# Attention denominators computed per token and head, masks moved to VectorE, ELU split and the range check moved

**Trace summary.** How to read it: one execution, slowest core, us unless ns; L and a number is a source line. 1 busy time by engine, 2 the same in 40 slices (tenths; PEclk the granted TensorE clock), 3 DMA queues, 4 the chain that set the end, 5 groups by cost and what they waited for, 6 DMA issues and landing times.

```text
span 158.2 us, 3232 instructions; the slowest of 8 cores (154.7 to 158.2 us)
## 1 busy us (share of the span) xinstructions
PE 134.4 (85%) x1250; PEld 80.8 (51%) x1250; DVE 124.9 (79%) x243; ACT 72.8 (46%) x118; POOL 75.2 (47%) x81
## 2 busy tenths in 40 slices
PE   6985992799999899895799898778999989999920
PEld 2333450476545367653556466346556756646510
DVE  7989965998897439999999999999995686633350
ACT  3136408534355597173435696524444236453400
POOL 8300053702258623388786557986847252245000
PEclk9999999579999999999999999999999999999985
DMA  4989480000000000000000000000000000040012
GB/s 136 192 259 268 62 266 14 4 0 0 0 0 0 6 2 0 0 4 0 4 2 4 0 0 4 0 4 0 4 0 0 4 0 0 2 135 0 0 65 82
DMA packets 4819, 6.02 MB, mean 38 GB/s; under 512 B 448, under 2 KB 3776, under 8 KB 4800
## 3 DMA queue, kind: packets, MB, share of 16 engines
q1 hardware_dynamic: 4800, 5.77, 13.4%
HBM read 4.72 MB, written 1.05 MB: 36 GB/s over the span
## 4 chain that ended last, share of the span: by engine, by line
PE 40%; DVE 29%; issue 9%; DMA 9%; SPq 5%; ACT 3%; POOL 1%; DVEq 0%; POOLq 0%
PE ps L1107 24%; DMA wqkv<-w_qkv 9%; PE ps L1164 7%; DVE xn L750 7%; DVE scores L826 3%; DVE h L770 3%; PE ps L1257 3%; DVE stats L695 3%; PE ps L1128 2%; SPq L284 2%; DVE xr L786 2%; DVE kcum L818 2%; DVE kT L799 2%; PE ps L1251 2%; PE ps L1233 1%
## 5 line engine op out<-in xcount | busy, mean ns | idle before, releaser
L358 POOL TENSOR_TENSOR hT<-h,hT 128x512 f16<-128x512 f32 x19 | 22.6, 1189 | 41.0 <-ACT hT L483 40.7
L1164 PE MATMUL ps<-wd,hT 128*128 128x256 f16 x192 | 25.8, 279 | 1.4 <-DVE hT L779 1.4
L1107 PE MATMUL ps<-xT,wu 128*128 128x512 f16 x96 | 25.6, 390 | 0.0
L1107 PE MATMUL ps<-xT,wg 128*128 128x512 f16 x96 | 24.7, 379 | 0.8 <-issue 0.8
L770 DVE SCALAR_TENSOR_TENSOR h<-ps,silu 128x512 f32<-128x512 f32 x24 | 16.4, 686 | 11.0 <-PE ps L1107 5.9
L483 ACT ACTIVATE hT<-h 128x512 f16<-128x512 f32 x24 | 15.1, 628 | 21.5 <-DVE h L770 21.5
L1164 PEld LDWEIGHTS ps<-wd,hT 128*128 128x128 f16 x192 | 19.1, 100 | 8.6 <-DVE hT L779 1.6
L476 ACT ACTIVATE silu<-ps 128x512 f32<-128x512 f32 x24 | 14.2, 591 | 14.9 <-PE ps L1107 14.8
L364 POOL TENSOR_TENSOR scores<-scores,causal 128x1024 f32<-128x1024 f32 x8 | 19.8, 2474 | 2.5 <-ACT scores L526 2.5
L1128 PE MATMUL ps<-ident,xn 128*128 128x128 f32 x48 | 8.3, 304 | 8.3 <-DVE xn L750 8.2
L1107 PEld LDWEIGHTS ps<-xT,wg 128*128 128x128 f16 x96 | 9.3, 98 | 10.0 <-issue 1.6
(11 more groups left out here) (103 smaller groups left out, 213.6 us busy)
## 6 DMA issues: line engine op xcount, KB each, us to landing
xr<-x SPq DMA_DIRECT2D x4, 256.0 KB, 6.9
out<-xr SPq DMA_DIRECT2D x4, 256.0 KB, 3.3
wg<-w_gate SPq DMA_DIRECT2D x3, 256.0 KB, 6.8
wu<-w_up SPq DMA_DIRECT2D x3, 256.0 KB, 7.0
wd<-w_down SPq DMA_DIRECT2D x1, 768.0 KB, 11.1
wqkv<-w_qkv SPq DMA_DIRECT2D x1, 768.0 KB, 13.8
wo<-w_out SPq DMA_DIRECT2D x1, 256.0 KB, 14.0
bv<-b_v SPq DMA_DIRECT2D x1, 128.0 KB, 10.2
```

Source lines behind the costliest of these rows:

```text
L358: nc.gpsimd.tensor_tensor(hT16[:, s // KF, s % KF, 1, :], h32[:, n % 2, :], hT16[:, s // KF, s % KF, 0, :], ALU.subtract).then_inc(h_lo_do ...
L1107: last = nc.tensor.matmul(dst, stationary, moving, start=(i == 0), stop=(i == len(terms) - 1))
L1164: last = nc.tensor.matmul(dst, part, (wd16 if split else wd)[:, k, :], start=(k == 0 and r == 0 and t % 2 == 0), stop=(k == KF - 1), skip_ ...
```

**Timings so far.**

- time, median of 3 runs: 159.66 us (159.15 to 160.44)
- the profiled execution: 160.47 us, span 158.2 us on core 0, the slowest of 8 (154.7 to 158.2)
- mean granted TensorE clock, core 0: 0.963
- PE busy: 134.4 us (85% of the span), 1250 matmuls
- DVE busy: 124.9 us (79%), 243 instructions
- ACT busy: 72.8 us (46%), 118
- POOL busy: 75.2 us (47%), 81

**Reference program.**

```python
x = x + 0.5 * ffn(LN(x))        # ffn(y) = (silu(y @ Wg.T) * (y @ Wu.T)) @ Wd.T, hidden 768, weights int / 127
x = x + attention(LN(x))
x = x + 0.5 * ffn(LN(x))

# attention: causal, linear
q, k, v = split(y @ qkv_w + qkv_b)              # by head
q1, k1 = elu(q) + 1, elu(k) + 1
context = sum_d q1[l, d] * cumsum_l(k1[l, d] * v[l, e])
norm    = sum_d q1[l, d] * cumsum_l(k1[l, d])
output  = context / (norm + 1e-6) @ out_w + out_b
```

**Patch.** The denominators become a [128 tokens x 64] block (4 blocks of tokens by 16 heads), inverted by VectorE in that shape, spread to 256 columns by ScalarE, transposed by TensorE and copied back by ScalarE. GpSimd and ScalarE no longer touch the scores: VectorE masks all four banks. In ELU, the minimum on VectorE gives way to a Relu of the negated input on ScalarE. The memsets of constants and of v_tok go behind the first transposes; the range check of the weights moves from the first FFN to the last one. The high parts of wqkv and wo are made later in ScalarE's order. FFN products take the two high-part terms first, so the first gate of a half can begin before the low part is there. PSUM banks and the orders of all engines are written anew; in the attention, the projections of the second half come before most of the first half's chunks.

```diff
...
-            nc.gpsimd.memset(zero[:, :], 0.0)
-            nc.gpsimd.memset(minus_one[:, :], -1.0)
-            nc.gpsimd.memset(minus_half[:, :], -0.5)
-            nc.gpsimd.memset(den_eps[:, :], DEN_EPS)
-            nc.gpsimd.memset(needed[:, 0:NL], P - 0.5)
-            nc.gpsimd.memset(needed[:, NL:2 * NL], 0.5)
-            for i, (most, fewest) in enumerate(LIMITS):
-                nc.gpsimd.memset(upper[:, i:i + 1], most)
-                nc.gpsimd.memset(lower[:, i:i + 1], fewest).then_inc(pool_consts_ready, 1)
-            for h in range(2):
-                nc.gpsimd.memset(v_tok[:, h], 0.0).then_inc(v_zeroed, 1)
-            pool.wait_ge(pool_consts_ready, NL)
+            nc.gpsimd.memset(zero[:, :], 0.0).then_inc(zeros_ready, 1)
+
+            def rest_of_constants():
+
+                pool.wait_ge(xt_done, 2)
+                nc.gpsimd.memset(minus_half[:, :], -0.5).then_inc(pool_consts_ready, 1)
+                nc.gpsimd.memset(needed[:, 0:NL], P - 0.5)
+                nc.gpsimd.memset(needed[:, NL:2 * NL], 0.5)
+                for i, (most, fewest) in enumerate(LIMITS):
+                    nc.gpsimd.memset(upper[:, i:i + 1], most)
+                    nc.gpsimd.memset(lower[:, i:i + 1], fewest).then_inc(pool_consts_ready, 1)
+                for h in range(2):
+                    for t in range(T):
+                        nc.gpsimd.memset(v_tok[:, h, t], 0.0).then_inc(v_zeroed, 1)
...
-            def mask_high(b, n):
-                pool.wait_ge(high_copied, b * N_CH + (n + 1))
-                own = half_scores(n, 2)
-                nc.gpsimd.tensor_tensor(own, own, causal[:, :].unsqueeze(1).unsqueeze(1).broadcast_to([P, 2, 4, P]),
-                                        ALU.mult).then_inc(high_masked, 1)
...
-            def x_plus_one(split, b, h, j):
+            def elu_parts(split, b, h, j):
+
                 c_att = 1.0 / (XN_UP * (W_UP if split else 1.0))
+                src = ps[:, QK_BANK[h][j], :]
                 act.wait_ge(proj_done, b * N_PROJ + (4 * h + j + 1))
 
                 act.wait_ge(kq_done, b * N_PROJ + (4 * h + j - 1 + 2))
-                act.wait_ge(bqk1_ready, 1)
-                nc.scalar.activation(elu_r[:, j % 2, :], ps[:, QK_BANK[h][j], :], ACT.Identity,
-                                     bias=bqk1[:, j:j + 1], scale=c_att).then_inc(lin_done, 1)
-
-            def exp_of_min(b, h, j):
-                act.wait_ge(min_done, b * N_PROJ + (4 * h + j + 1))
-                nc.scalar.activation(elu_e[:, j % 2, :], elu_e[:, j % 2, :], ACT.Exp,
-                                     bias=minus_one[:, 0:1]).then_inc(elu_done, 1)
+                act.wait_ge(bias_steps, 1)
+                nc.scalar.activation(elu_e[:, j % 2, :], src, ACT.Relu, bias=minus_bqk[:, j:j + 1],
+                                     scale=-c_att).then_inc(relu_done, 1)
+                nc.scalar.activation(elu_r[:, j % 2, :], src, ACT.Identity, bias=bqk1[:, j:j + 1],
+                                     scale=c_att).then_inc(lin_done, 1)
+                act.wait_ge(relu_done, b * N_PROJ + (4 * h + j + 1))
+                nc.scalar.activation(elu_e[:, j % 2, :], elu_e[:, j % 2, :], ACT.Exp, scale=-1.0).then_inc(elu_done, 1)
...
-            def copy_den(b, h, f):
-                act.wait_ge(den_done, b * 4 + (2 * h + f + 1))
+            def spread_inverse(b, h):
+
+                act.wait_ge(inverse_done, b * 2 + (h + 1))
+                nc.scalar.activation(inverse_rows.rearrange("p t (h d) -> p (t h) d", d=D),
+                                     inverse[:, :, :].rearrange("p t h -> p (t h)").unsqueeze(2).broadcast_to([P, T * H, D]),
+                                     ACT.Copy).then_inc(inverse_spread, 1)
+
+            def copy_rden(b, h, i):
+                act.wait_ge(rt_done, b * N_VP + (2 * h + i + 1))
                 if h:
 
-                    act.wait_ge(rden_ready, b * N_CH + T)
-                nc.scalar.activation(den[:, f, :], ps[:, DEN_BANK[h][f], :], ACT.Identity,
-                                     bias=den_eps[:, 0:1]).then_inc(den_copied, 1)
-
-            def copy_high(b, n):
-                act.wait_ge(s_done, b * N_CH + (n + 1))
-                if n > 1:
-                    act.wait_ge(pv_done, b * N_CH + (n - 1))
-                nc.scalar.activation(half_scores(n, 2), pair_of_banks(SC_BANK[n], 2), ACT.Copy).then_inc(high_copied, 1)
...
                 silu_of(b, 1)
-                hi_of_h(split, b, 0)
-                if split:
-                    hi_of_w(wqkv, wqkv16, w_qkv_loaded)
                 silu_of(b, 2)
                 hi_of_h(split, b, 1)
-                if split:
-                    hi_of_w(wo, wo16, w_out_loaded)
                 silu_of(b, 3)
                 hi_of_h(split, b, 2)
-                hi_of_h(split, b, 3)
                 silu_of(b, 4)
                 copy_xt(split, b, 2, 0)
+                hi_of_h(split, b, 3)
+                if split:
+                    hi_of_w(wqkv, wqkv16, w_qkv_loaded)
+                silu_of(b, 5)
                 copy_xt(split, b, 2, 1)
-                silu_of(b, 5)
                 hi_of_h(split, b, 4)
+                if split:
+                    hi_of_w(wo, wo16, w_out_loaded)
...
-            def min_of(b, h, j):
-
-                dve.wait_ge(lin_done, b * N_PROJ + (4 * h + j + 1))
-                nc.vector.tensor_scalar(elu_e[:, j % 2, :], elu_r[:, j % 2, :], 1.0, None, ALU.min).then_inc(min_done, 1)
...
+            def mask_high(b, n):
+                dve.wait_ge(s_done, b * N_CH + (n + 1))
+                if n > 1:
+                    dve.wait_ge(pv_done, b * N_CH + (n - 1))
+                nc.vector.tensor_tensor(half_scores(n, 2), pair_of_banks(SC_BANK[n], 2),
+                                        causal[:, :].unsqueeze(1).unsqueeze(1).broadcast_to([P, 2, 4, P]),
+                                        ALU.mult).then_inc(high_masked, 1)
...
-            def reciprocals(b, n):
-                h, tok = chunk(n)
-                if n % T == 0:
-                    dve.wait_ge(den_copied, b * 4 + (2 * h + 2))
+            def reciprocals(b, h):
+
+                dve.wait_ge(den_done, b * 2 + (h + 1))
                 if h:
-                    own(o_done, b * N_CH + (n - T + 1))
-                nc.vector.reciprocal(rden[:, :, tok], den[:, :, tok]).then_inc(rden_ready, 1)
+                    dve.wait_ge(inverse_spread, b * 2 + 1)
+                nc.vector.tensor_scalar(den[:, :], ps[:, DEN_BANK[h], 0:T * H], DEN_EPS, None, ALU.add).then_inc(den_taken, 1)
+                own(den_taken, b * 2 + (h + 1))
+                nc.vector.reciprocal(inverse[:, :, :].rearrange("p t h -> p (t h)"), den[:, :]).then_inc(inverse_done, 1)
...
-                nc.vector.tensor_scalar(bqk1[:, :], bqk[:, :], 1.0, None, ALU.add).then_inc(bqk1_ready, 1)
+                nc.vector.tensor_scalar(bqk1[:, :], bqk[:, :], 1.0, None, ALU.add)
+                nc.vector.tensor_scalar(minus_bqk[:, :], bqk[:, :], -1.0, None, ALU.mult).then_inc(bias_steps, 1)
...
-                if split:
-                    largest_gate_up(0)
...
                 gate_times_up(split, b, 17)
+                if split:
+                    largest_gate_up(0)
                 lo_of_h(split, b, 17)
                 gate_times_up(split, b, 18)
+                if split:
+                    largest_gate_up(1)
                 residual(split, b, 2, 0)
                 residual(split, b, 2, 1)
                 gate_times_up(split, b, 19)
+                if split:
+                    largest_down()
                 gate_times_up(split, b, 20)
+                if split:
+                    largest_qkv()
                 gate_times_up(split, b, 21)
+                if split:
+                    largest_out()
+                    compare_with_limits()
                 gate_times_up(split, b, 22)
                 lo_of_h(split, b, 22)
                 gate_times_up(split, b, 23)
+                if split:
+                    decide()
                 lo_of_h(split, b, 23)
                 residual(split, b, 3, 0)
                 residual(split, b, 3, 1)
                 part, col = divmod(m * P, THIRD)
                 cols = slice(col, col + P)
                 if split:
-                    return [(w16[:, part, k, cols], xT16[:, h, k, r, :]) for k in range(KE) for r in (HI, LO)]
+                    return [(w16[:, part, k, cols], xT16[:, h, k, r, :]) for r in (HI, LO) for k in range(KE)]
                 return [(w[:, part, k, cols], xT[:, h, k, :]) for k in range(KE)]
...
+                for i, (stationary, moving) in enumerate(terms):
+                    if split and m == 0 and i == KE:
+                        pe.wait_ge(xt_lo_done, count)
+                    last = nc.tensor.matmul(ps[:, GATE_BANK[n], :], stationary, moving,
+                                            start=(i == 0), stop=(i == len(terms) - 1))
+                last.then_inc(gate_done, 1)
...
-            def denominators(b, h, f):
```

(136 more changed lines are left out.)

480 lines of the change are left out of this document (199 added, 281 removed).

**Estimate beforehand.** The prediction took VectorE to set the pace in the attention, and waits and a slow clock to cost time in the first FFN: 159.7 - 4 (attention) - 5 (first FFN) = 150.7 us, range 146 to 157 us.

**After the run.** New time over old: 0.9394, so faster.

The changed kernel takes 150.43 us (median of 4 runs, 149.19 to 151.63) against 159.59 us: a ratio of 0.9394, 95% interval 0.9313 to 0.9475, so about 9.7 us or 6% faster. The chip has a slower state in which some runs fall (here the one of 151.63 us): medians in this document keep such runs and ratios leave them out, so sizes in us are taken from the ratios, times 159.6 us. In the profiled execution (149.19 us) the eight cores span 144.0 to 147.2 us.

A forecast was written before the change was run, and what follows sets the result against it.

The forecast's parts named there:

- VectorE sets the pace in the attention: Attention, 62 to 112 us: VectorE is busy 49.52 of 50 us, TensorE 42.63, so VectorE sets the pace.
- The attention gains 4 us: Attention: VectorE falls to about 43 us, as much as TensorE; with imperfect overlap the stage takes about 46 us, 4 gained.
- TensorE trades its products about evenly: Attention: TensorE gives up wide float32 products for transposes of the inverse, about even in time.
- Two small reciprocals and the additions are 1.2 us: Attention, VectorE: two reciprocals of 64 columns and two additions of epsilon take, by estimate, about 1.2 us.
- The masks cost VectorE 9.6 us: Attention: VectorE gets eight more masks like the eight it has, 9.6 us.
- the forecast's 6.4: VectorE's balance: reciprocals 13.9 and minima 3.3 us off, masks 9.6 and small reciprocals with additions 1.2 on, 6.4 us less.
- 5 us from the first FFN, of at most 4.1 + 2.6: First FFN: later wqkv copy and maxima gone from VectorE gain 5 us, of at most 4.1 (wait) + 2.6 (slow clock).
- Part of the slow clock should go: First FFN: granted clock 0.81; TensorE's busy 13.87 us would be 11.2 at full 2.4 GHz; part of that should go.
- The maxima cost nothing in the last FFN: Last FFN: the maxima return where VectorE is busy 6.20 of 15 us behind a full TensorE; nothing counted for them.
- The strongest way to a slower kernel: Attention: five-step inverse and serial masks delay TensorE about 1 us per chunk; early gain 2 us; about 162 us; slower 0.07.

**Why the prediction was right, and which steps of it missed.**

The prediction was 150.7 us, 4 us from the attention and 5 us from the first FFN; measured are 150.4 us and a ratio of 0.9394, a gain of 9.7 us. The mechanism was right and the two parts came out near their sizes, but several steps behind them were off and made up for one another, so that the total is within 1 us is partly luck.

The main cause: TensorE stood idle for results that came through VectorE's queue, in the attention and in the first FFN, and the change shortened that queue. TensorE's busy time hardly changed (134.4 and 133.0 us), its idle time fell from 23.8 to 14.1 us.

In the attention VectorE's time was what was short. With nothing but the old reciprocals' load, 13.9 us, put back on VectorE, the changed kernel took 158.4 us, 8.0 us more, all of it lost by the end of the attention. That load is larger than the net 8.5 us that the change took off VectorE, so the run shows the dependence and not how much of the gain comes from it. In the first FFN two things stood in the queue. One was ScalarE's wait for the load of wqkv, 4.1 us on the slowest core, behind which VectorE's piece of wqkv waited 3.1 us, and TensorE 4.1 us for a normalised tile; with nothing but the weights' float16 pieces back in their old places the changed kernel took 158.2 us, 7.7 us more. The other was the range check (its five large maxima are 7.65 us of VectorE); with nothing but the check back in the first FFN it took 154.0 us, 4.3 us more.

How the gain divides is read from the other direction, by adding to the old kernel. Moving the weights' pieces later gave 1.9 us, moving the range check a further 3.7 us, moving the memsets and one cast 0.6 us (within the measurement's uncertainty), and the rest of the change, the attention with all new orders, 3.5 us: 9.7 us together. Each step is uncertain by 1.4 to 1.9 us. So about 6 of the 9.7 us come from what was moved around the attention.

Point by point:

- "VectorE sets the pace in the attention": right. From 62 to 112 us it was busy 49.52 of 50 us and TensorE 42.63; afterwards 41.05 and 48.26, and VectorE waits for TensorE there. With the three outer moves alone the old attention stayed as it was, with TensorE idle for 6.1 to 6.6 us of this stretch on the eight cores.
- "The attention gains 4 us": 3.5 +/- 1.7 us measured for all that is left beside the outer moves, of which about 0.7 us are there before the attention begins (the first FFN's first residual addition starts at 32.7 instead of 33.4 us). The picture behind the size was off: I took VectorE and TensorE as equally full, 43 us each, and poorly overlapped, with the stage at 46 us. They overlap well: TensorE is busy for 97% of those 50 us, in which it now does more of its work than before.
- "TensorE trades its products about evenly": wrong. The denominators' products were 4.5 us; now they are 3.8 us and the transposes of the inverse 2.5 us, 1.8 us more.
- "Two small reciprocals and the additions are 1.2 us": 1.1 + 0.4 = 1.5 us. A reciprocal of a quarter of the columns took 554 ns, a third of 1736 and not a quarter.
- "The masks cost VectorE 9.6 us": right, the eight more took 9.8 us. VectorE's busy time fell by 8.5 us in all against the forecast's 6.4; 2.7 us of it are three small operations at the start that the forecast didn't have. What it left unpriced on the side of the gain is the shorter way of the scores: for two of a chunk's four banks 1.0 us of copy and 2.4 us of GpSimd give way to 1.2 us of VectorE. With half of the masks back on ScalarE and GpSimd the changed kernel took 155.7 us, 6.1 us more, although VectorE was then idle for 15.2 of the 50 us: TensorE stood 3.0 us for GpSimd's masks at two chunks. The places of copies and masks in the two engines' orders were chosen by hand there, and part of the 6.1 us may be theirs.
- "5 us from the first FFN, of at most 4.1 + 2.6": 1.9 + 3.7 = 5.6 us measured, and here the size is luck. I named the wait for wqkv first; alone it was worth 1.9 us, since VectorE, full at 17.79 of 18 us with the maxima still there, took its place. A wait seen once on the slowest core isn't its worth: another queue stood right behind it.
- "Part of the slow clock should go": from 22 to 40 us it went (granted clock 0.81 before, 1.00 after, on the slowest cores), but a new slow stretch came, 0.80 from 56 to 62 us. Over the whole span the mean granted clock rose from 0.963 to 0.981. No run separates what this is worth.
- "The maxima cost nothing in the last FFN": right. TensorE is busy 15.00 of 15 us there.
- Left out: the start. Before, three operations on 32x32 elements took 1061 ns each beside GpSimd's memset of v_tok, now 173 ns; the first tile is normalised at 8.8 instead of 11.8 us, and the first gate begins at 12.1 to 13.8 instead of 15.8 us. Moving the memsets alone (with the cast out of their way) brought the old kernel's first gate to 13.9 to 15.3 us and was worth 0.6 us at the end.

The strongest way to a slower kernel, five steps of the inverse in a row and four masks in series, did not come. The profile shows two waits of TensorE for masks, 0.9 us together, two more of 0.8 us together, without a releaser named, ahead of the chunks' products with the state, and none for the inverse.

VectorE also lost time to GpSimd in the kernel with half of the masks back: it was rid of 9.7 us of masks, and its busy time fell only from 116.4 to 113.5 us (medians of the eight cores), because other instructions took longer (the second scan of a pair 2207 instead of 1275 ns, the maximum for kT 1099 instead of 798). The Trainium skill ("SBUF — State Buffer", section "Who interferes with whom") says that a VectorE instruction with two SBUF inputs contends with a GpSimd instruction that reads SBUF, while one with at most one SBUF input, outside the two-port modes, does not. The traces agree: the scan and the maximum, both inputs in SBUF, were longer in the kernel with GpSimd's masks, one scan is seen under such a mask, and the mask whose scores come from PSUM stayed at 1218 against 1225 ns. The same section says that casts and tensor-scalar operations can take both ports, and that whoever comes second is blocked for the other's whole instruction; here a cast waited longer than that, for nearly all of eight memsets in a row. This contention is no part of the change's gain: in the kernel before, the same instructions with as many masks on GpSimd took 22.7 us, and in the changed one 22.5 us.

What isn't settled: how the last 3.5 us divide between the new denominators, the masks, ELU, the order of the FFN's terms and the order of the engines. Each alone on the old kernel wasn't tried.

**What to carry to other kernels.**

Undoing a part of a tuned whole gives its price when all else is out of the way, adding it to the old kernel gives its price when all else is still there; here the same step was worth 7.7 us one way and 1.9 the other, and only a chain from old to new adds up. Before work is moved to GpSimd to relieve VectorE, look at two things: the way of the results, which got 2.2 us longer here for half a chunk's scores, and what VectorE does at the same time. Where both of its inputs are in SBUF, part of the relief can be lost, and here the read straight from PSUM was the better form. Where one core's span stands out in every run, look for an instruction of many times its usual length on that core: moving memsets behind the first transposes cost 3 us of the slowest core's time until one cast was moved out of their way.

**What the runs showed of the hardware that was not expected.**

- GpSimd's back-to-back memsets can hold a cast of VectorE for all of their length: 3.75 us instead of 0.53, on one core of eight of the old kernel with late memsets; where the cast's record shows 0.53 or 0.99 it began as closely behind the first memset, by 0.27 us. The changed kernel has it too, on one core (3.16 us), where the cast stands behind both low parts and holds nothing up. What decides between the two isn't shown.
- The same in the old kernel's first microseconds: three tensor-scalar operations of 32x32 took 3.2 us beside two memsets of 1.8 us, and 0.52 us without them.
- A float32 product of 8 columns took 254 ns, hardly less than one of 128 columns (279 ns): narrow moving operands saved little.
- The granted clock fell to 0.80 from 56 to 62 us in the changed kernel, a stretch in which TensorE was busy 3.36 of 6 us and waited once for 2.64 us; before the change it was 0.81 from 22 to 40 us, around a wait of 4.1 us.
